# First attention of a two-layer kernel: fewer rows turned on TensorE, fewer and larger transfers, reciprocals on GpSimd

### What is the reference?

```python
def _L0_attn_ref(x, Wq, Wkv, Wo, bo, rel_emb):       # x is already layer-normalised
    q = (x @ Wq).reshape(b, n, h, d).transpose(0, 2, 1, 3)        # b 2, n 1024, h 16, d 64
    k, v = jnp.split(x @ Wkv, 2, axis=-1)
...
    dots = jnp.einsum('bhid,bhjd->bhij', q, k) * scale
    dots = dots + _rel_bias(rel_emb, n)[None]
    attn = jax.nn.softmax(dots, axis=-1)
    out = jnp.einsum('bhij,bhjd->bhid', attn, v)
    return out.transpose(0, 2, 1, 3).reshape(b, n, h * d) @ Wo + bo
...
x = x + _L0_attn_ref(_layernorm(x, axis=-1), ...)
```

### Which lines change?

TensorE turns the first head's row in every fourth step instead of every second (and two rows of the last group); VectorE turns the rest. VectorE's read pattern takes every fourth element, so that the 32 partitions of a source block spread over all 128 in one transfer: 4 transfers a group. GpSimd makes the reciprocal, as the sum to the power of minus one, ahead of its multiplication. The first pair's weights and tables are loaded inside the normalisation's block; the bias row is made from four blocks of 32 partitions and copied by ScalarE rather than VectorE; ScalarE's table for the exponent is loaded ahead.

```diff
     def sync(self, sp):
+        S, a = self.S, self.a
         for b in range(BATCH):
-            sp.dma_start(self.S.X[:, b * TPB:(b + 1) * TPB, :],
-                         self.x[b, :, :].rearrange("(i p) d -> p i d", p=P)).then_inc(self.got_x[b], 16)
-        sp.dma_start(self.onehot[:, :], self.bucket_onehot).then_inc(self.got_emb, 16)
-        sp.dma_start(self.emb[:, :], self.rel_emb).then_inc(self.got_emb, 16)
-        sp.wait_ge(self.vec_copied, 4)
-        sp.dma_start(self.S.bias_vec, self.bias_row[:, :]).then_inc(self.vec_stored, 16)
+            sp.dma_start(S.X[:, b * TPB:(b + 1) * TPB, :],
+                         a["L0_attn_x"][b, :, :].rearrange("(i p) d -> p i d", p=P)).then_inc(self.got_x[b], 16)
+        sp.dma_start(self.onehot[:, :], a["bucket_onehot"]).then_inc(self.got_emb, 16)
+        for c in range(self.CHUNKS):
+            sp.dma_start(self.emb[c * BUCKETS:(c + 1) * BUCKETS, :], a["L0_attn_rel_emb"]).then_inc(self.got_emb, 16)
+        S.load_weights(sp, 0)
+        sp.wait_ge(self.vec_copied, self.CHUNKS)
+        sp.dma_start(S.bias_vec, self.bias_row[:, :]).then_inc(self.vec_stored, 16)
         sp.wait_ge(self.vec_stored, 16)
-
+        S.load_tables(sp, 0)
...
     def tensor(self, pe):
-        pe.wait_ge(self.got_emb, 32)
-        for c in range(4):
-            pe.matmul(self.bias_ps[:, c, :], self.emb[:, :], self.onehot[:, c * BANK:(c + 1) * BANK],
+        pe.wait_ge(self.got_emb, 16 + 16 * self.CHUNKS)
+        for c in range(self.CHUNKS):
+            rows = slice(c * BUCKETS, (c + 1) * BUCKETS)
+            pe.matmul(self.bias_ps[:, c, :], self.emb[rows, :], self.onehot[rows, :],
                       start=True, stop=True).then_inc(self.vec_ready, 1)
...
-    def vector(self, dve):
-        for c in range(4):
-            dve.wait_ge(self.vec_ready, c + 1)
-            dve.tensor_copy(self.bias_row[:, c * BANK:(c + 1) * BANK], self.bias_ps[:, c, :]).then_inc(self.vec_copied, 1)
+    def after_root(self, act, g):
+        if g < 2:
+            for c in range(2 * g, 2 * g + 2):
+                act.wait_ge(self.vec_ready, c + 1)
+                act.activation(self.bias_row[:, c * BANK:(c + 1) * BANK], self.bias_ps[:, c, :],
+                               ACT.Copy).then_inc(self.vec_copied, 1)
...
     PER_GROUP, GROUP_RING, FLAT_RING = 2, 3, 2
     GQ, GROUPS = PER_GROUP * P, STEPS // PER_GROUP
     PV_LAG = 4
-    FLAT_ROWS = 3
+    TURN_EVERY = 4
+    LAST_BY_PE = ((STEPS - PER_GROUP, 0), (STEPS - 1, 1),)
     BLOCK = 32
...
-    def flat_rows(m, h):
-        return FLAT_ROWS * (m // 2) + (h if m % 2 == 0 else 1 + h + 1)
+    bo_in, pool_made = sem("bo_in"), sem("pool_made")
+
+    def by_pe(m, h):
+        return (m % TURN_EVERY == 0 and h == 0) or (m, h) in LAST_BY_PE
+    FIRST_FLAT = 0
+    def place(m, h):
+        return 2 * h + m % PER_GROUP
+    ROWS = [(m, h) for m in range(STEPS) for h in range(2)]
+    PE_ROW = {row: n for n, row in enumerate(row for row in ROWS if by_pe(*row))}
+    FLAT_ROW = {row: n for n, row in enumerate(row for row in ROWS if not by_pe(*row))}
...
-        flat = held.enter_context(nc.sbuf_tensor("flat", [P, FLAT_RING, QUADS, FLAT_ROWS, PER_QUAD], FP32))
+        flat = held.enter_context(nc.sbuf_tensor("flat", [P, FLAT_RING, QUADS, 2 * PER_GROUP, PER_QUAD], FP32))
         probsT = held.enter_context(nc.sbuf_tensor("probsT", [P, GROUP_RING, QUADS, 2 * PER_GROUP, PER_QUAD], FP32))
...
             def move(G):
-                sp.wait_ge(flat_turned, FLAT_ROWS * (G + 1))
+                steps = range(PER_GROUP * G, PER_GROUP * (G + 1))
+                sp.wait_ge(flat_turned, max(FLAT_ROW[row] for row in FLAT_ROW if row[0] in steps) + 1)
                 if G >= GROUP_RING:
                     sp.wait_ge(pv_done, G - GROUP_RING + 1)
+                places = [place(*row) for row in FLAT_ROW if row[0] in steps]
+                lo, hi = min(places), max(places) + 1
                 for src in range(QUADS):
-                    for dst in range(QUADS):
-                        sp.dma_start(probsT[dst * BLOCK:(dst + 1) * BLOCK, G % GROUP_RING, src, 1:4, :],
-                                     flat[src * BLOCK:(src + 1) * BLOCK, G % FLAT_RING, dst, :, :]).then_inc(moved[G % 2], 16)
-            load(sp, 0)
+                    sp.dma_start(probsT[:, G % GROUP_RING, src, lo:hi, :],
+                                 flat[src * BLOCK:(src + 1) * BLOCK, G % FLAT_RING, :, lo - FIRST_FLAT:hi - FIRST_FLAT, :]
+                                 ).then_inc(moved[G % 2], 16)
...
-            def turn_probs(m):
-                pe.wait_ge(probs_scaled, 2 * m + 1)
-                if m >= PER_GROUP:
-                    pe.wait_ge(turned_copied, m // PER_GROUP)
+            def turn_probs(m, h):
+                pe.wait_ge(probs_scaled, 2 * m + h + 1)
+                if PE_ROW[m, h] > 0:
+                    pe.wait_ge(turned_copied, PE_ROW[m, h])
                 for kb in range(KB):
-                    last = pe.transpose(turned[:, kb * P:(kb + 1) * P], probs[:, m % RING, 0, kb * P:(kb + 1) * P],
+                    last = pe.transpose(turned[:, kb * P:(kb + 1) * P], probs[:, m % RING, h, kb * P:(kb + 1) * P],
                                         S.ident[:, :])
                 last.then_inc(probs_turned, 1)
...
                 if part == 0:
-                    pe.wait_ge(turned_copied, G + 1)
-                    pe.wait_ge(moved[G % 2], 256 * (G // 2 + 1))
+                    last_step = PER_GROUP * G + PER_GROUP - 1
+                    pe.wait_ge(turned_copied, max(PE_ROW[row] for row in PE_ROW if row[0] <= last_step) + 1)
+                    pe.wait_ge(moved[G % 2], 64 * (G // 2 + 1))
...
-                if m % PER_GROUP == 0:
-                    turn_probs(m)
+                if by_pe(m, 0):
+                    turn_probs(m, 0)
...
-                    if (m - RING) % PER_GROUP == 0 and h == 0:
-                        dve.wait_ge(probs_turned, (m - RING) // PER_GROUP + 1)
+                    if by_pe(m - RING, h):
+                        dve.wait_ge(probs_turned, PE_ROW[m - RING, h] + 1)
                     else:
-                        dve.wait_ge(flat_turned, flat_rows(m - RING, h))
+                        dve.wait_ge(flat_turned, FLAT_ROW[m - RING, h] + 1)
                 dve.nop(nofuse=True)
                 dve.tensor_tensor_reduce(probs[:, m % RING, h, :], scores[:, h, :], table[:, parity, h, t * P:t * P + SEQ],
                                          -1.0, 3e38, ALU.add, ALU.min, neg_max[:, m % RING, h:h + 1]).then_inc(biased, 1)
-            def invert_sum(m, h):
-                dve.wait_ge(exp_done, 2 * m + h + 1)
-                dve.reciprocal(inv[:, m % RING, h:h + 1], sums[:, m % RING, h:h + 1]).then_inc(sums_inverted, 1)
             def turn_flat(m, h):
                 G, s = divmod(m, PER_GROUP)
                 dve.wait_ge(probs_scaled, 2 * m + h + 1)
-                if s == 0 and G >= FLAT_RING:
-                    dve.wait_ge(moved[G % 2], 256 * (G // 2))
-                dve.transpose(flat[:, G % FLAT_RING, :, 2 * h + s - 1, :].rearrange("p q (k j) -> p q k j", j=BLOCK),
-                              probs[:, m % RING, h, :].rearrange("p (k q j) -> p q k j", q=QUADS, j=BLOCK)).then_inc(flat_turned, 1)
+                if s == 0 and ((m, 0) not in FLAT_ROW or h == 0) and G >= FLAT_RING:
+                    dve.wait_ge(moved[G % 2], 64 * (G // 2))
+                dve.transpose(flat[:, G % FLAT_RING, :, place(m, h) - FIRST_FLAT, :].rearrange("p q (k j) -> p q k j", j=BLOCK),
+                              probs[:, m % RING, h, :].rearrange("p (k j q) -> p q k j", q=QUADS, j=BLOCK)).then_inc(flat_turned, 1)
...
                 for h in range(2):
                     bias_max(m, h)
-                for h in range(2):
-                    invert_sum(m, h)
             turn_flat(0, 1)
             for m in range(STEPS):
                 u, t = divmod(m, TILE_STEPS)
                 if m + LOOK < STEPS:
                     bias_max(m + LOOK, 0)
                     bias_max(m + LOOK, 1)
-                    invert_sum(m + LOOK, 0)
-                if (m + 1) % PER_GROUP == 1:
+                if (m + 1, 0) in FLAT_ROW:
                     turn_flat(m + 1, 0)
-                if m + LOOK < STEPS:
-                    invert_sum(m + LOOK, 1)
-                if m + 1 < STEPS:
+                if (m + 1, 1) in FLAT_ROW:
                     turn_flat(m + 1, 1)
...
         def _(pool):
+            pool.memset(minus_one[:, :], -1.0).then_inc(pool_made, 1)
+            pool.wait_ge(pool_made, 1)
             pool.wait_ge(bo_in, 16)
             pool.tensor_tensor(S.X[:, :, :], S.X[:, :, :], bo_rows[:, None, :].broadcast_to([P, TILES, DIM]),
-                               ALU.add).then_inc(bo_added, 1)
+                               ALU.add).then_inc(pool_made, 1)
             for m in range(STEPS):
                 for h in range(2):
+                    pool.wait_ge(exp_done, 2 * m + h + 1)
```

(91 more changed lines are left out.)

### Where does the old version spend its time?

One profiled execution on the slowest core, in us unless ns is written; L12 is line 12 of the kernel. 1 busy time (PEld: TensorE's weight loads), 2 busy tenths in 40 slices (PEclk: granted clock), 3 DMA queues, 4 the chain that ended last, 5 costly groups with the idle time before them and its releaser, 6 DMA issues. The chain is left out here.

```text
span 1323.9 us, 20879 instructions
## 1 busy us (share of the span) xinstructions
PE 1171.0 (88%) x7014; PEld 704.6 (53%) x7014; DVE 964.3 (73%) x2117; ACT 650.6 (49%) x1294; POOL 600.9 (45%) x349
## 2 busy tenths in 40 slices
PE   6799999999999999999997599999589998786475
PEld 2345555555555555555454456666456666665344
DVE  3788788888888788887885354444557778856996
ACT  2666566666666566656653122222257777222221
POOL 1776676777677676766774000000033453201243
PEclk9999999999999999999998689999679999896697
DMA  5466676766767667676656100000100000100000
GB/s 152 119 145 151 175 183 159 185 171 174 184 158 185 165 173 185 158 182 177 151 145 152 48 13 12 25 12 13 33 19 2 1 3 1 50 33 0 0 8 24
DMA packets 80698, 129.93 MB, mean 98 GB/s; under 512 B 23350, under 2 KB 46486, under 8 KB 80550
## 3 DMA queue, kind: packets, MB, share of 16 engines
q1 hardware_dynamic: 69366, 115.69, 34.1%
q10 hardware_dynamic: 11232, 12.98, 4.0%
HBM read 26.70 MB, written 1.23 MB: 21 GB/s over the span
## 5 line engine op out<-in xcount | busy, mean ns | idle before, releaser
L443 POOL TENSOR_TENSOR probs<-probs,row_inv 128x1024 f32<-128x1024 f32 x256 | 479.5, 1894 | 201.1 <-DVE row_inv L397 201.1
L451 ACT ACTIVATE probs<-probs,neg_max 128x1024 f32<-128x1024 f32 x256 | 293.6, 1148 | 258.6 <-DVE neg_max L393 258.6
L393 DVE CUSTOM_DVE_ANT_0 probs<-scores,bias_table 128x1024 f32<-128x1024 f32 x256 | 300.9, 1210 | 27.3 <-PE scores L283 26.3
L283 PE MATMUL scores<-kT,qT 64*128 64x512 f32 x1024 | 256.1, 619 | 15.7 <-DVE neg_max L393 15.4
L349 PE MATMUL out_ps<-probsT,v 128*64 128x256 f32 x2048 | 252.4, 389 | 15.3 <-issue 8.2
L403 DVE STREAM_TRANSPOSE flat<-probs 128x1024 f32<-128x1024 f32 x192 | 234.0, 1230 | 18.9 <-DMA probsT<-flat 12.2
L349 PEld LDWEIGHTS out_ps<-probsT,v 128*64 128x64 f32 x2048 | 139.3, 138 | 165.0 <-issue 84.1
L283 PEld LDWEIGHTS scores<-kT,qT 64*128 64x128 f32 x1024 | 88.7, 187 | 133.6 <-issue 71.0
L561 PE MATMUL hidden_ps<-XT,w 128*128 128x512 f32 x256 | 118.4, 606 | 0.5 <-DVE hidden L631 0.5
L756 POOL TENSOR_TENSOR l_probs_n<-l_probs,l_inv 128x1024 f32<-128x1024 f32 x32 | 60.6, 1894 | 104.5 <-DVE l_inv L882 104.5
L593 ACT ACTIVATE silu<-hidden_ps 128x512 f32<-128x512 f32 x64 | 38.2, 597 | 128.9 <-PE hidden_ps L561 128.9
(11 more groups left out here) (269 smaller groups left out, 1497.7 us busy)
## 6 DMA issues: line engine op xcount, KB each, us to landing
probsT<-flat SPq DMA_DIRECT2D x1024, 96.0 KB, 2.2
bias_table<-bias_vec ACTq DMA_DIRECT2D x60, 192.0 KB, 3.5
bias_table<-bias_vec SPq DMA_DIRECT2D x4, 960.0 KB, 8.1
w<-in_L_ffn_w SPq DMA_DIRECT2D x16, 128.0 KB, 2.1
X<-in_L_attn_x SPq DMA_DIRECT2D x2, 512.0 KB, 5.5
w2s<-in_L_ffn_w SPq DMA_DIRECT2D x8, 128.0 KB, 2.2
slotT<-rank_dram SPq DMA_DIRECT2D x2, 512.0 KB
out<-X SPq DMA_DIRECT2D x4, 256.0 KB, 2.3
```

Source lines behind the costliest of these rows:

```text
L283: last = pe.matmul(scores[:, h, half * BANK:(half + 1) * BANK], qT[h * DH:(h + 1) * DH, b, t * P:(t + 1) * P], kT[h * DH:(h + 1) * DH, b, ...
L393: dve.tensor_tensor_reduce(probs[:, m % RING, h, :], scores[:, h, :], table[:, parity, h, t * P:t * P + SEQ], -1.0, 3e38, ALU.add, ALU.min ...
L443: pool.tensor_tensor(probs[:, m % RING, h, :], probs[:, m % RING, h, :], inv[:, m % RING, h:h + 1].broadcast_to([P, SEQ]), ALU.mult).then_ ...
L451: act.activation(probs[:, m % RING, h, :], probs[:, m % RING, h, :], ACT.Exp, bias=neg_max[:, m % RING, h:h + 1], scale=-1.0, accum_out=su ...
```

### What were the times without the change?

| what | value |
|---|---|
| time, median of 3 runs | 1321.8 us |
| profiled execution, its own time | 1325.75 us |
| its span in the profile | 1323.9 us |
| first biased row of the attention starts | 32.87 us |
| last addition of the attention starts | 743.18 us |
| busy in the 92 us from 300 to 392 | PE 91.21, DVE 76.80, POOL 64.93, ACT 57.79 us |
| granted TensorE clock there | 1.00 |
| share of the DMA engines there | 0.69, at 173 GB/s |
| addition of an output tile by VectorE (4 in that stretch) | 649 ns |
| transfers from `flat` to `probsT` | 1024 of 96.0 KB, 2.2 us from issue to landing |

### What was expected?

The prediction took TensorE to set the pace in the middle of the first attention; 17 us from the middle, 10 from the end and 7 from the start sum to 34 us less, so 1288 us, range 1268 to 1312.

### What happened to the run time?

The kernel now needs 7.3% more time.

The changed kernel takes 1419.1 us (median of 4 runs, 1414.6 to 1424.1) against 1321.6 us: a ratio of 1.0735, 95% interval 1.0692 to 1.0778. It is 97.5 us slower, where 34 us less had been forecast.

What follows compares the result with a forecast made beforehand.

Steps and rivals of the forecast that it cites:

- TensorE set the pace before, at 5.29 us a step, and with half of its turns could do 5.06: Middle of the first attention: TensorE sets the pace; keeping 32 of 64 turns saves about 28 us over 126 steps.
- VectorE takes 30 rows more at 1.23 us each; a step with two such rows is 4.9 us: First attention: VectorE's step with two turned rows takes 4.9 us, no shorter than TensorE's 4.88.
- 17 us from the middle: First attention's middle: about 28 us gained, less 0.05 to 0.15 us a step of TensorE waiting for VectorE, leaves some 17.
- GpSimd can carry the powers: First attention: GpSimd, busy 3.8 of 5.1 us, can carry two small powers a step, as an estimate.
- 10 us at the end, 7 at the start: End: four issues a group and two rows in the last save 10 us; start: first biased row about 7 us earlier.
- The strongest way to the other side: VectorE's turned row: stride-four read or GpSimd's power makes it 1.7 us, step about 5.9, kernel near 1385; slower overall: 0.11.

### Why was the prediction wrong?

**The main cause: a row turned by VectorE in 32 x 32 blocks takes 2.07 us when it is read with a stride of four elements, in place of 1.23, and VectorE then sets the pace of the first attention.** With this read pattern alone put back in the changed kernel the time fell from 1419.1 to 1313.4 us; with it alone put into the kernel before, the time rose from 1322.9 to 1447.7 (one run). The 222 rows cost 451.3 us of VectorE in place of 265.1.

Point by point:

- *TensorE set the pace before, at 5.29 us a step, and with half of its turns could do 5.06.* Right, but not the whole of it. TensorE was busy 91.21 of 92 us, and over the whole middle a step took 5.35 us (684.6 us for 128). When the read was at unit stride and half the transfers were left out, a step fell to 5.08 us with TensorE busy 140.00 of 140. (From 5.29 to 5.06 is 29 us over 126 steps, not 28.) But the queue of transfers was as full as TensorE: 139 were issued in those 92 us, 0.66 us each, so the 16 of a group took 10.6 us, which is two steps. The forecast took SyncE's pace into account at the end of the attention only.
- *VectorE takes 30 rows more at 1.23 us each; a step with two such rows is 4.9 us.* This step failed. The 1.23 us came from rows read in runs of 32 neighbours, and the change altered that read, for all 222 rows and not only for the 30. Nothing in the profile before had a price for the new pattern. A row came to 2.07 us and a step with two of them to 6.24 us on VectorE, far past TensorE's. At unit stride such a step took VectorE 4.57 us.
- *17 us from the middle.* This would have failed with the good read too. In the changed kernel with unit-stride reads the middle took 685.6 us against 684.6 before. The term left out was the transfers. VectorE has two buffers for turned rows, and a buffer is free again only when its group's last transfer has landed. The forecast counted issues, from 16 to 4 a group, but the larger transfers, with more bytes (131.37 MB in their queue against 115.69), took as long altogether: from a group's first issue to its last landing 12.3 us before, and with unit-stride reads 10.9 us for a group of three rows and 14.1 for one of four. One of the two buffers always held the groups of four rows, and it was in use without a break: 21.45 us for four steps, 5.36 a step. VectorE waited 45.3 us for transfers. With two of four transfers left out the kernel took 1279.1 us, 0.964 of before. Whether the bytes or the number of transfers in flight do it was not separated.
- *GpSimd can carry the powers.* Right, with little to spare. A power took 0.55 us; taking it out changed nothing at unit stride (0.9900 against 0.9929 of before), and under the strided read it gave back some 9 us of the 141 it keeps GpSimd busy. But with half the transfers left out, where a step took 5.08 us, GpSimd needed 4.96 of them: a faster step would have met it next.
- *10 us at the end, 7 at the start.* Right in kind, and near in sum: from the last turned row to the last addition 25.7 us became 14.6, and the first biased row came at 28.20 us in place of 32.87, so 11.1 and 4.7 us.
- *The strongest way to the other side*, a row of 1.7 us and a kernel near 1385, was the case that came: its mechanism was right and its price too low by 0.37 us a row. All ways of being slower together had been given a chance of 0.11.

The Trainium skill, page "SBUF — State Buffer", under "Door 1: The DMA port swizzle (why `[64,N]` ≈ `[32,N]`)", says that SBUF is read in lines of 16 bytes and that an access which crosses to a new line pays for it. A stride of four 4-byte elements puts every read in a new line, and the trace agrees that such a read costs more, 2.07 us against 1.23. No run used another stride, so it is not shown that the line is the reason. The Trainium skill's list there of what can be strided for free, which has "4 fp32", would give no loss if it is taken as a stride of four; by these runs that reading is wrong for VectorE's block transposes.

### What carries over to other kernels?

A duration read from a profile belongs to its access pattern: when a change alters the stride of an operation on an engine that is nearly full, that row has no price yet, and the chance of the bad case should be large until it has one. When many small transfers become few large ones, count the time until the source buffer is free again, not only the issues. And work moved from the slowest engine to the next one is paid there as work and as time that its buffers are held.

### What did the runs show of the hardware?

- VectorE's 32 x 32 block transposes of 128 x 1024 float32: 1.23 us with runs of 32 neighbours, 2.07 to 2.08 with a stride of four elements, in the four kernels that have this read, whatever the transfers and the power did beside it.
- GpSimd's power of a 128 x 1 column by a 128 x 1 column takes 0.55 us, where VectorE's reciprocal of the same column takes 0.153.
- With four transfers of 384 or 512 KB from 32 partitions each a group, and unit-stride reads, the DMA engines stood at a share of 0.88 and 200 GB/s; with the 16 of 96 KB of before, at 0.70 and 177 GB/s in the same stretch (300 to 440 us). From a group's first issue to its last landing the 16 took 12.3 us, four of 384 KB 10.9 and four of 512 KB 14.1 (means by the times in the traces, groups 12 to 57): fewer transfers did not land sooner.
- Four matrix products of 32 rows each, placed on four different blocks of 32 partitions, took 1.90 us in the start of the kernel after; before, on one block, they took 7.00. The granted clock was 1.00 in both.
